# Rounding the gate and up weights in PSUM by TensorE, in pieces of 4, 4 and 3 blocks, with the down weights prepared on GpSimd

### Which function is being tuned?

```python
def fp4_quant_dequant(x):                       # blocks of 16 along the last dimension
    xb = x.reshape(shape[:-1] + (shape[-1] // 16, 16))
    scale = jnp.maximum(jnp.max(jnp.abs(xb), -1, keepdims=True) / 6.0, 1e-12)
    xn = xb / scale
    q = _GRID[jnp.searchsorted(_MID, jnp.abs(xn))] * jnp.sign(xn) * scale
    return q.reshape(shape)

def fp4_linear(x, w):
    return jnp.einsum('bsk,nk->bsn', fp4_quant_dequant(x), fp4_quant_dequant(w))

gate = fp4_linear(x, w_gate)                    # w_gate, w_up: (704, 256)
y = fp4_linear(x, w_up)
h = jax.nn.silu(gate) * y
return fp4_linear(h, w_down)                    # w_down: (256, 704)
```

### Which lines change?

Gate and up weights come in pieces of 4, 4 and 3 blocks; the first two are loaded in halves of 512 columns, with the first x tile between them, and the first x pair is loaded as single tiles. VectorE writes the normalized values to PSUM banks that TensorE has opened with identity turns; TensorE adds the magic number to them with one bf16 matmul and takes it away with a second one, and VectorE multiplies the rounded values with the step. GpSimd no longer works on these pieces. For the two pieces of the down weights GpSimd takes over normalization and the addition as well. In the stage k = 2 the turn of the first h comes after all gate and up products of tile 2, and VectorE forms the first h one stage earlier. Scales move from PSUM to SBUF, and the order of the list changes.

```diff
-            PIECES = 3
+            PIECES = 4
             WIDTH = PIECES * D
             NB = WIDTH // FP4_BLOCK
             ROWS = 2 * F // P
+            DOWN_TILES = KF // 2
...
-        turned = [banks[n] for n in (1, 2, 7, 1, 2, 1, 7, 2, 5, 7, 2, 7)]
-        held = [0, 0, 0, 1, 2, 4, 3, 5]
-
-        y_w = [gu[1][:, 0:width] for width in widths]
-        w_amax, w_inv = ([gu[1][:, 2 * BANK + at + 64 * (j % 2):2 * BANK + at + 64 * (j % 2) + widths[j] // FP4_BLOCK]
-                          for j in range(J)] for at in (0, 128))
+        turned = [banks[n] for n in (1, 2, 1, 2, 5, 7, 5, 7, 6, 7)]
+        held = [0, 0, 1, 2, 0, 0, 5, 6, 0, 8]
+
+        y_w = [(banks[3], banks[4]) if j % 2 == 0 else (banks[5], banks[7]) for j in range(GU)]
...
         def load_quantized(sp):
-            for j, job in enumerate(jobs):
-                if j in (1, 3):
-                    load_x(sp, j // 3)
-                if job is None:
-                    sp.dma_start(w[j][:, :], down_w[(j - GU) * P:(j - GU + 1) * P, :]).then_inc(w_in[j], 16)
-                else:
-                    sp.dma_start(w[j][:, :], gate_up_w[job.start * D * P:job.stop * D * P].rearrange("(p n) -> p n", p=P)).then_inc(w_in[j], 16)
-            for q in range(2, TILES // 2):
+            halves = [[cols for _, cols in parts(j)] for j in range(2)]
+            load_part(sp, 0, halves[0][0], 0)
+            load_x_tile(sp, 0)
+            load_part(sp, 0, halves[0][1], J)
+            for n in range(2):
+                load_part(sp, 1, halves[1][n], (1, J + 1)[n])
+            load_part(sp, 2, slice(0, widths[2]), 2)
+            load_x_tile(sp, 1)
+            for j in range(GU, J):
+                load_part(sp, j, slice(0, F), j)
+            for q in range(1, TILES // 2):
                 load_x(sp, q)
...
+        def amax_dve(dve, j, only=None):
+            ch = w_chain(dve, j)
+            for n, cols in parts(j) if j < 2 else [(0, slice(0, widths[j]))]:
+                if only is None or n == only:
+                    dve.wait_ge(w_in[J + j if n else j], 16)
+                    ins = dve.tensor_reduce(w_amax[j % 2][:, of_blocks(cols)], blocks(w[j][:, cols], FP4_BLOCK), AX.X, ALU.max,
+                                            apply_absolute_value=True)
+            if only != 0:
+                ch.step(ins)
...
         def normal_dve(dve, j):
-            ch = Chain(dve, w_chains[j % 2], j // 2, 4)
+            ch = w_chain(dve, j)
             ch.k = 3
             ch.last()
-            if j > 0:
-                dve.wait_ge(w_codes_ready, j)
-            ch.step(dve.tensor_tensor(blocks(y_w[j], FP4_BLOCK), blocks(w[j][:, :], FP4_BLOCK),
-                                      spread(w_inv[j], FP4_BLOCK), ALU.mult))
-
-        def codes_dve(dve, j):
-            dve.wait_ge(w_abs_ready, j + 1)
-            dve.tensor_tensor(w[j][:, :], w_magic[j % 3][:, 0:widths[j]], y_w[j], ALU.add).then_inc(w_codes_ready, 1)
+            for n, cols in parts(j):
+                if j < 2:
+                    dve.wait_ge(w_codes_ready, 2 * j + n + 1)
+                ch.step(dve.tensor_tensor(blocks(y_w[j][n][:, 0:cols.stop - cols.start], FP4_BLOCK), blocks(w[j][:, cols], FP4_BLOCK),
+                                          spread(w_inv[j % 2][:, of_blocks(cols)], FP4_BLOCK), ALU.mult))
+            ch.close()
 
         def quantize_act(act, j):
-
-            act.wait_ge(w_chains[j % 2], j // 2 * 4 + 4)
-            curve(act, y_w[j], w_magic[j % 3][:, 0:widths[j]]).then_inc(w_abs_ready, 1)
+            if j >= GU:
+                act.wait_ge(w_code_ready, j - GU + 1)
+                act.wait_ge(w_codes_ready, SEEDS + 2 * (j - GU + 1))
+                curve(act, w[j][:, :], w_magic[j % 3][:, 0:F]).then_inc(w_abs_ready, 1)
+                return
+            counts = []
+            for n, cols in parts(j):
+                act.wait_ge(w_chains[j % 2], j // 2 * W_STEPS + 4 + n)
+                counts.append(square(act, y_w[j][n][:, 0:cols.stop - cols.start], w_magic[j % 3][:, cols]))
+            for n, cols in parts(j):
+                raised(act, w_magic[j % 3][:, cols], counts[n]).then_inc(w_abs_ready, 1)
...
+        def normal_pool(pool, j):
+            y = blocks(w[j][:, :], FP4_BLOCK)
+            pool.wait_ge(w_chains[1], W_STEPS + 4 * (j - GU) + 3)
+            pool.tensor_tensor(y, y, spread(dn_inv[:, of_down(j)], FP4_BLOCK), ALU.mult).then_inc(w_code_ready, 1)
 
         def codes_pool(pool, j):
-
-            pool.wait_ge(w_codes_ready, j + 1)
+            ch = Chain(pool, w_code_ready, 0, CODE_STEPS, J - GU + (j - GU) * CODE_STEPS)
+            which, found = of_down(j), W_STEPS + 4 * (j - GU)
+            y, magic = w[j][:, :], w_magic[j % 3][:, 0:F]
+            pool.wait_ge(w_abs_ready, 2 * GU + j - GU + 1)
+            ch.done(pool.tensor_tensor(y, magic, y, ALU.add))
+            ch.done(pool.tensor_tensor(y, magic, y, ALU.subtract))
+            pool.wait_ge(w_chains[1], found + 4)
+            pool.wait_ge(w_turned_ready, 2 * (j - 1))
+            pool.memset(wq[j % 2][:, F:HW], 0.0)
+            ch.step(pool.tensor_tensor(blocks(wq[j % 2][:, 0:F], FP4_BLOCK), blocks(y, FP4_BLOCK),
+                                       spread(dn_scale[:, which], FP4_BLOCK), ALU.mult))
+            ch.close()
+
+        SEEDS = 4
+
+        def seed_banks_pe(pe):
+
+            for n in (0, 1):
+                for bank in y_w[n]:
+                    turn(pe, bank, [ident[:, :]] * (BANK // P)).then_inc(w_codes_ready, 1)
+
+        def round_pe(pe, j):
+
+            for n, cols in parts(j):
+                pe.wait_ge(w_abs_ready, 2 * j + n + 1)
+                to, magic = y_w[j][n][:, 0:cols.stop - cols.start], w_magic[j % 3][:, cols]
+                pe.matmul(to, ident_b[:, :], magic, start=False, stop=False, skip_group_check=True)
+                pe.matmul(to, minus_ident_b[:, :], magic, start=False, stop=True, skip_group_check=True)\
+                  .then_inc(w_codes_ready, 1)
...
+        def scale_codes_dve(dve, j):
             if j >= 2:
-                pool.wait_ge(w_turned_ready, 2 * (j - 1))
-            n = widths[j]
-            if jobs[j] is None:
-                pool.memset(wq[j % 2][:, n:WIDTH], 0.0)
-            pool.tensor_tensor(wq[j % 2][:, 0:n], w_magic[j % 3][:, 0:n], w[j][:, :], ALU.subtract)\
-                .then_inc(w_code_ready, 1)
-            pool.wait_ge(w_code_ready, j + 1)
-            pool.tensor_tensor(blocks(wq[j % 2][:, 0:n], FP4_BLOCK), blocks(wq[j % 2][:, 0:n], FP4_BLOCK),
-                               spread(w_scale[j % 3][:, 0:n // FP4_BLOCK], FP4_BLOCK), ALU.mult).then_inc(w_row_ready, 1)
+                dve.wait_ge(w_turned_ready, 2 * (j - 1))
+            for n, cols in parts(j):
+                dve.wait_ge(w_codes_ready, SEEDS + 2 * j + n + 1)
+                dve.tensor_tensor(blocks(wq[j % 2][:, cols], FP4_BLOCK), blocks(y_w[j][n][:, 0:cols.stop - cols.start], FP4_BLOCK),
+                                  spread(w_scale[j % 3][:, of_blocks(cols)], FP4_BLOCK), ALU.mult).then_inc(w_row_ready, 1)
 
         def turn_weights_pe(pe, j):
-            if 2 * j == EARLY:
-                pe.wait_ge(w_lo_ready, EARLY - 1)
-                keep_going(pe, bank_of(EARLY + 1), 8)
-            pe.wait_ge(w_row_ready, j + 1)
+            pieces = [[wq[j % 2][:, col:col + P] for col in turns[u][1]] for u in (2 * j, 2 * j + 1)]
             for u in (2 * j, 2 * j + 1):
                 if u == EARLY + 2:
 
-                    pe.wait_ge(gu_used, 1)
-                elif u >= EARLY:
-                    pe.wait_ge(w_lo_ready, u - 1)
-                    if u == EARLY:
-                        pe.wait_ge(w_chains[(J - 1) % 2], (J - 1) // 2 * 4 + 4)
-                        pe.wait_ge(x_chain, x_steps(2) + 2)
+                    pe.wait_ge(xlo_ready, 4)
                 elif held[u]:
-                    if u == EARLY - 1:
-                        keep_going(pe, xd, 6)
                     pe.wait_ge(w_lo_ready, held[u])
-                turn(pe, bank_of(u), [wq[j % 2][:, col:col + P] for col in turns[u][1]]).then_inc(w_turned_ready, 1)
...
+            if j >= GU:
+                pe.wait_ge(w_code_ready, J - GU + (j - GU + 1) * CODE_STEPS)
+                for n, u in enumerate((2 * j, 2 * j + 1)):
+                    turn(pe, bank_of(u), pieces[n]).then_inc(w_turned_ready, 1)
+                return
+            count = len(pieces[0])
+            for half in range(2):
+                pe.wait_ge(w_row_ready, 2 * j + half + 1)
+                for n, u in enumerate((2 * j, 2 * j + 1)):
+                    for b in range(half * 2, min(half * 2 + 2, count)):
+                        m = pe.matmul(bank_of(u)[:, b * P:(b + 1) * P], pieces[n][b], ident[:, :], is_transpose=True,
+                                      start=(b == 0), stop=False, skip_group_check=True)
+                    if half == 1:
+                        m.then_inc(w_turned_ready, 1)
...
```

(138 more changed lines are left out.)

67 lines of the change are left out of this document (35 added, 32 removed).

### What does the profiler show before the change?

How to read it: one execution, slowest core, us unless ns; L and a number is a source line. 1 busy time by engine, 2 the same in 40 slices (tenths; PEclk the granted TensorE clock), 3 DMA queues, 4 the chain that set the end, 5 groups by cost and what they waited for, 6 DMA issues and landing times.

```text
span 238.7 us, 3802 instructions; the slowest of 8 cores (236.9 to 238.7 us)
## 1 busy us (share of the span) xinstructions
PE 207.6 (87%) x1251; PEld 169.1 (71%) x1251; DVE 181.3 (76%) x404; ACT 157.0 (66%) x344; POOL 142.2 (60%) x212
## 2 busy tenths in 40 slices
PE   0069699799999997999997899999898998988975
PEld 0058587588898886977675446767698997777975
DVE  2998879978898668476988856787857377799881
ACT  2468787587778779579777778573374557645642
POOL 3388768965787844694797666864615022535660
PEclk9999999999999999799999999999999999999999
DMA  6999600000000000000000000000000000000001
GB/s 171 272 293 338 128 8 1 1 0 3 0 0 3 1 0 0 4 0 0 0 3 0 22 1 0 3 1 0 4 0 0 3 0 0 3 1 0 0 25 66
DMA packets 6611, 8.08 MB, mean 34 GB/s; under 512 B 2560, under 2 KB 4736, under 8 KB 6592
## 3 DMA queue, kind: packets, MB, share of 16 engines
q1 hardware_dynamic: 6592, 7.84, 11.5%
HBM read 7.19 MB, written 0.52 MB: 32 GB/s over the span
## 4 chain that ended last, share of the span: by engine, by line
PE 57%; DVE 14%; ACT 14%; POOL 8%; issue 5%; DMA 2%; DVEq 0%; POOLq 0%
PE gu L317 5%; PE gu L318 5%; PE hT_ps L327 4%; PE gu L322 4%; PE hT_ps L1582 3%; PE xd L318 3%; PE xd L317 3%; PE xd L322 3%; PE hT_ps L334 2%; POOL hq L587 2%; PE gu L1207 2%; PE gu L1572 2%; PE gu L1211 2%; POOL hq L590 2%; PE gu L1208 2%
## 5 line engine op out<-in xcount | busy, mean ns | idle before, releaser
L317 PE MATMUL gu<-gu_hi,f_xT_hi 128*128 128x512 f32 (+1 forms) x70 | 27.6, 394 | 0.0
L318 PE MATMUL gu<-gu_lo,f_xT_hi 128*128 128x512 f32 (+1 forms) x70 | 26.3, 375 | 0.0
L587 POOL TENSOR_TENSOR hq<-h_magic,h_room 128x704 f32<-128x704 bf16 (+1 forms) x12 | 18.0, 1503 | 13.8 <-DVE h_room L689 13.8
L322 PE MATMUL gu<-gu_hi,f_xT_lo 128*128 128x512 f32 (+1 forms) x72 | 21.2, 376 | 0.0
L573 POOL TENSOR_TENSOR xq<-x_magic,f_xn 128x256 f32<-128x256 bf16 x12 | 8.6, 719 | 20.4 <-DVE f_xn L679 20.3
L327 PE MATMUL gu<-ident,wq 128*128 128x128 f32 x23 | 4.3, 317 | 14.6 <-POOL wq L455 14.0
L317 PE MATMUL xd<-dn_hi,hT_hi 128*128 128x256 f32 x60 | 16.9, 304 | 0.0
L590 POOL TENSOR_TENSOR hq<-hq,scale 128x704 f32<-128x704 f32 (+1 forms) x12 | 16.1, 1344 | 0.9
L318 PE MATMUL xd<-dn_lo,hT_hi 128*128 128x256 f32 x60 | 16.1, 290 | 0.0
L317 PEld LDWEIGHTS gu<-gu_hi,f_xT_hi 128*128 128x128 f32 x70 | 13.2, 188 | 2.2 <-ACT gu_lo L491 0.4
L318 PEld LDWEIGHTS gu<-gu_lo,f_xT_hi 128*128 128x128 f32 x70 | 13.2, 189 | 1.5
(11 more groups left out here) (364 smaller groups left out, 754.1 us busy)
## 6 DMA issues: line engine op xcount, KB each, us to landing
in_raw<-in_L_attn_in_proj_w SPq DMA_DIRECT2D x1, 1160.0 KB, 12.7
w<-in_gate_up SPq DMA_DIRECT2D x3, 384.0 KB, 6.2
X<-in_L_attn_x SPq DMA_DIRECT2D x4, 256.0 KB, 8.8
fc_raw<-in_L_attn_fc_w SPq DMA_DIRECT2D x1, 1024.0 KB, 15.5
pj_raw<-in_L_attn_proj_w SPq DMA_DIRECT2D x1, 1024.0 KB, 16.9
w<-in_L_ffn_w_down SPq DMA_DIRECT2D x2, 352.0 KB, 10.1
out_raw<-in_L_attn_out_proj_w SPq DMA_DIRECT2D x1, 512.0 KB, 13.4
out_x<-X SPq DMA_DIRECT2D x4, 128.0 KB, 1.7
```

The source lines that it names most:

```text
L317: pe.matmul(out, w_hi, m_hi, start=start, stop=False, skip_group_check=shared)
L318: return pe.matmul(out, w_hi, m_lo, start=False, stop=False, skip_group_check=shared)
L322: return pe.matmul(out, w_lo, m_hi, start=False, stop=stop, skip_group_check=shared)
L587: pool.tensor_tensor(hq[:, odd, cols], h_magic[:, odd, cols], h[:, odd, cols], ALU.subtract)\
```

### What were the times without the change?

| what | value |
|---|---|
| time, median of 3 runs | 240.83 us (240.25 to 259.7) |
| time of the profiled execution | 240.47 us |
| its span, slowest core (all cores) | 238.7 us (236.9 to 238.7 us) |
| PE, DVE, ACT, POOL busy | 207.6, 181.3, 157.0, 142.2 us |
| granted TensorE clock, cores | 0.993 to 1.0 |
| chain that ended last | PE 57%, DVE 14%, ACT 14%, POOL 8%, issue 5%, DMA 2% |

### What did the forecast say?

No engine alone bounds the first 47 us; TensorE does from about 50 us. First h 1 to 2.5 us sooner plus about 2 us of filled wait gives 3 to 4.5, taken as 3.8: 240.8 - 3.8 = 237.0 us, range 234.3 to 240.3.

### What happened to the run time?

New time over old: 1.052, so slower.

The changed kernel took 253.31 us (median of 4 runs, 252.29 to 254.04), against 240.75 us before: the ratio is 1.052, with a 95% interval of 1.0482 to 1.0557. It is slower by some 12.5 us. All ratios here compare fast runs; a few slow ones, such as the 259.7 us among those before, stand apart. The span of the profiled execution grew from 238.7 to 251.0 us.

A forecast was written before the change was run, and what follows sets the result against it.

The forecast's parts named there:

- The steady state keeps what the start gives: From about 50 us on TensorE is the bound, 9.85 of 10 us busy, so the start's gain is kept to the end.
- The last gate and up weights come several us sooner: At the start, GpSimd passes of 1.65 and 1.49 us per piece go; the last two blocks come several us sooner.
- VectorE loses four passes, so the first h is known 3 us sooner: At the start, VectorE loses four down-weight passes of about 0.89 us, 3.6 us; first h known some 3 us earlier.
- GpSimd is done with the first h at 44 to 45.5 us: Before the first h, GpSimd's new work, near 12 us, begins at about 23 us; first h 1 to 2.5 us sooner.
- strongest way to the other side: GpSimd's 12 us run late, down weights and first h come 2 us later, TensorE waits; the kernel ends near 243 us.
- TensorE fills the wait for the first h: With the turn of h behind tile 2's products, TensorE fills its wait for the first h: about 2 us more gained.

### Why was the prediction wrong?

The prediction was 3.8 us faster, from three steps: the last gate and up weights come several us sooner, the first h is known some 3 us sooner, and the first h behind the products of tile 2 lets TensorE fill its wait. The kernel became 12.5 us slower.

**The main cause.** The new order of the start brings x tiles 1 to 3 and the first h late. Two losses make up most of it. GpSimd's passes over the down weights begin late and then stand between the x tiles in its queue: with these passes cut to 16 of 704 columns the kernel took 247.1 us, 5.8 us given back. The first h behind all products of tile 2 holds up ScalarE, and through it VectorE: with the h put back between the gate and up products of tile 2 it took 248.0 us, 4.7 us given back. Both together took 243.8 us and gave back 9.1 of the 12.5 us. Rounding the third piece earlier and loading the first piece in one transfer, on top of these, gave another 1.9 us. The last 1.5 us (0.6%, interval 0.4 to 0.9%) were not separated.

The thin passes do not price the change exactly. They take out 12.4 us of GpSimd's work, where the kernel before had 5.9 us of it, so some of the 5.8 us is work that the kernel before did too. How much is due to the two passes moved to GpSimd, and how much to all of them beginning late, is not shown. With these two passes back on VectorE the kernel took 253.7 us, but that edit also made TensorE wait 3.97 us for VectorE ahead of the products of tile 1.

How far the first h slipped says nearly how far the whole kernel did, since the order of the stages behind it is unchanged. From the slowest core of the profiled executions:

| kernel | x tile 1, 2, 3: GpSimd's last pass begins, us | first h turned, us | span, us |
|---|---|---|---|
| before | 28.1, 36.8, 42.4 | 46.5 | 238.7 |
| after | 34.4, 42.8, 51.0 | 58.5 | 251.0 |
| first h in the queue | 33.6, 41.8, 50.0 | 53.9 | 246.1 |
| GpSimd's down passes on 16 columns | 35.2, 41.1, 47.1 | 55.0 | 245.5 |
| both | 34.8, 40.5, 46.5 | 50.7 | 241.3 |
| both, third piece early, first in one transfer | 32.9, 38.3, 44.3 | 48.5 | 239.1 |

In every row the kernel ends 190.5 to 192.5 us after the turn of the first h. The first column is less sure: up to tile 1 the second to fifth kernels are alike but for the thin passes, and it reads 33.6 to 35.2 us.

**The steady state keeps what the start gives: right.** The start's loss was kept in full. The turn of the first h slipped by 12.0 us, the span grew by 12.3 us, and from 70 us on TensorE was 9.7 of 10 us busy.

**The last gate and up weights come several us sooner: wrong.** Two GpSimd passes of 1.65 and 1.49 us a piece left the path, but a round through ScalarE's and TensorE's queues came into it. VectorE could not go on until TensorE had rounded, TensorE waited for ScalarE's magic numbers, and ScalarE first had copies to make that TensorE released only behind its first products: 4.70 us of idle VectorE before it scaled the third piece at 28.19 us. The first gate and up product began at 23.1 us against 23.9 before, the gate of tile 0 was complete (ScalarE's silu) at 36.9 against 35.4. The step counted the passes taken away and not the handovers put in.

**VectorE loses four passes, so the first h is known 3 us sooner: wrong.** VectorE was 8.29 of 10 us busy between 20 and 30 us before and 5.16 after. What it did not do there it had to do later: it finished its last pass over the first h at 50.4 us, where it had finished it at 43.0, so the h was known 7.4 us later and not 3 us sooner. The run that gave VectorE those passes back took 253.7 us, hardly slower than the 253.3 us of the changed kernel, though VectorE was then 9.75 of 10 us busy from 40 to 50 us. The work of the four passes was not what decided.

**GpSimd is done with the first h at 44 to 45.5 us: wrong, it was 54.6 us.** The sum of its work was about right, 12.4 us for the eight passes over both down pieces. Its start was not. Only one of the eight passes, the first normalizing one at 23.5 us, ran before 30 us; the others went between 35.0 and 48.6 us, without a break, among the x tiles. The prediction filled GpSimd from 23 us on by adding up busy time, where it was idle for 8 of the 10 us from 20 to 30 us. The last pass over the first h then began at 53.2 us, where it had begun at 45.07. The prediction named the late run of this work behind VectorE and ScalarE as its strongest way to the other side, but priced it at 2 us.

**TensorE fills the wait for the first h: wrong, and with the wrong sign.** It was judged on TensorE alone. ScalarE is in order too, and in that stage it now copies the turned last down piece and the turned h before it makes the magic numbers of the next x tile. VectorE waited 5.03 us for these, until 60.04 us, and with it the second h. With the first h put back between the products of tile 2, the kernel took 248.0 us. The kernel before had a wait of 0.96 us for the first h and 1.31 us of filler; the prediction's 2 us for it are about their sum. They could have been won on TensorE only if nothing else had waited for the h's turn.

**The clock was not thought of.** TensorE's granted clock, 1.00 from 25 to 50 us before on all cores, was 0.73 to 0.86 after by core, so in part of that stretch the engine ran at 1.2 GHz and not at 2.4. Ahead of it TensorE had gaps, as the 2.31 us before the rounding at 27.48 us. A 128x512 product took 0.63 us there and 0.40 us at the full clock. The Trainium skill, TensorE: Matmul & The Clock Gate, section "What's actually happening", says that the clock is gated by how busy the array has been; the rows agree in kind. How much of the loss is the clock's was not tested by itself. In the changed kernel the chain of waits lay with GpSimd from 35.1 to 51.6 us, so slow products there should have cost little. With the first h put back they lay on the chain: from 48.9 to 51.5 us products followed each other every 0.43 us, where 0.23 us is seen at the full clock, an estimated 1.2 us. From 10 to 20 us the clock was 0.50 to 0.73 on five cores of the changed kernel and 1.00 on three, and these three were hardly faster as a group (spans of 247.9 to 249.8 us, against 247.4 to 251.0 us). From 25 to 50 us the edits raised the clock too: it was 0.86 on all cores in the kernels with thin passes, and 0.95 to 1.00 in that of the last row of the table. So part of what they gave back may be the clock's.

### What carries over to other kernels?

When a pass moves to another engine, look at which in-order queue it enters and what stands ahead of it there; its busy time says little. Work moved out of an idle stretch into a full one can cost up to its whole length. Leaving it out on that engine (16 of 704 columns) gives a bound in one run: 12.4 us of passes left out gave back 5.8 us here. A stage put "behind" on one engine is put behind on every engine that has a step in it, so follow what each of them was to do next.

### What did the runs show of the hardware?

VectorE's passes with both operands in SBUF took far longer while GpSimd worked on the down weights. Of three passes over 128x256 in the changed kernel two took 1.68 and 1.66 us beside it, and the one that ran while GpSimd waited took 0.48; one over 128x704 took 2.22 us. With the factor in PSUM they took 0.48 and 0.88 us. The Trainium skill, SBUF — State Buffer, section "Who interferes with whom", says that such a VectorE instruction contends with a GpSimd instruction that reads SBUF; the rows agree. Getting the short passes back changed the time by nothing that can be measured (1.0254 against 1.0228), and VectorE then waited 3.73 us for ScalarE instead.

A transfer issued third of several did not land soon for being small. On the slowest core of the changed kernel VectorE could start on the second half of the first piece, 256 KB issued from 1.69 us on, at 8.1 us; over all cores of the seven kernels with halves it started between 5.0 and 8.1 us. On the whole piece of 512 KB, issued first, it started between 4.2 and 6.3 us, over all cores of three kernels.
